# Queries and values in two PSUM banks taken in turn, the output product behind the values, and another order in the head

**Profile.** One profiled execution on the slowest core, in us unless ns is written; L12 is line 12 of the kernel. 1 busy time (PEld: TensorE's weight loads), 2 busy tenths in 40 slices (PEclk: granted clock), 3 DMA queues, 4 the chain that ended last, 5 costly groups with the idle time before them and its releaser, 6 DMA issues. The chain is left out here.

```text
span 662.3 us, 10800 instructions
## 1 busy us (share of the span) xinstructions
PE 528.5 (80%) x2652; PEld 403.6 (61%) x2660; DVE 449.3 (68%) x1390; ACT 364.3 (55%) x992; POOL 283.2 (43%) x289
## 2 busy tenths in 40 slices
PE   5857698877899999999989889997850899999700
PEld 4522155445677777777867678986730688888500
DVE  3564978587968788777665675557631488888748
ACT  2688784664778668684645646654510355455300
POOL 2133554445665356564046117105444155555600
PEclk9986588998999999999999899999985799999955
DMA  7221657654422113200972009501267357897385
GB/s 246 67 68 25 177 169 206 193 183 163 164 96 96 31 67 96 95 1 4 310 224 74 4 2 324 194 1 69 75 197 218 113 169 240 269 297 238 100 364 214
DMA packets 88602, 96.74 MB, mean 146 GB/s; under 512 B 7234, under 2 KB 80602, under 8 KB 87530
## 3 DMA queue, kind: packets, MB, share of 16 engines
q1 hardware_dynamic: 77498, 75.66, 37.3%
q0 software_dynamic: 6144, 17.34, 7.1%
q10 hardware_dynamic: 4912, 3.17, 1.8%
HBM read 60.20 MB, written 35.78 MB: 145 GB/s over the span
## 5 line engine op out<-in xcount | busy, mean ns | idle before, releaser
L954 PE MATMUL ps<-big 128*128 128x256 f32 (+6 forms) x1856 | 439.7, 377 | 62.2 <-ACT big L850 24.8
L954 PEld LDWEIGHTS ps<-big 128*128 128x128 f32 (+2 forms) x1864 | 302.8, 183 | 154.2 <-ACT big L850 32.8
L595 POOL TENSOR_TENSOR big<-big 128x512 f32<-128x512 f32 x64 | 86.7, 1355 | 139.7 <-DVE big L1461 108.1
L630 POOL DMA_INDIRECT dispatched<-big x64 | 62.2, 972 | 84.8 <-DVE big L1657 49.8
L844 ACT ACTIVATE big<-big 128x256 f32<-128x256 f32 x128 | 57.9, 500 | 65.1 <-DVE big L1580 64.7
L659 POOL DMA_INDIRECT expert_out<-big x64 | 61.4, 959 | 56.2 <-issue 43.0
L1569 DVE CUSTOM_DVE_ANT_0 big<-ps,big 128x256 f32<-128x256 f32 x128 | 49.0, 420 | 48.9 <-PE ps L954 45.9
L833 ACT ACTIVATE big<-big 128x256 f32<-128x256 f32 x128 | 63.4, 499 | 2.3 <-DVE big L1569 2.1
L751 ACT ACTIVATE big<-big 128x255 f32<-128x255 f32 x128 | 56.9, 498 | 1.8 <-issue 0.9
L934 ACT ACTIVATE big<-ps 128x256 f32<-128x256 f32 x64 | 24.5, 383 | 41.2 <-PE ps L1313 40.8
L954 PE MATMUL ps<-big,ident 128*128 128x512 f32 x68 | 46.5, 773 | 0.6 <-POOL big L595 0.3
(11 more groups left out here) (199 smaller groups left out, 643.4 us busy)
## 6 DMA issues: line engine op xcount, KB each, us to landing
dispatched<-initrec SPq DMA_DIRECT2D x8, 1092.0 KB, 9.0
big<-dispatched SPq DMA_DIRECT2D x32, 273.0 KB
big<-state_rows SPq DMA_DIRECT2D x16, 512.0 KB, 5.4
expert_out<-zeros SPq DMA_DIRECT2D x8, 1024.0 KB, 7.6
big<-in_L_ffn_w_gate SPq DMA_DIRECT2D x32, 256.0 KB, 5.2
big<-in_L_ffn_w_up SPq DMA_DIRECT2D x32, 256.0 KB, 5.4
big<-in_L_ffn_w_down SPq DMA_DIRECT2D x32, 256.0 KB, 5.4
big<-expert_out SPq DMA_DIRECT2D x3, 2048.0 KB, 14.1
```

The costliest lines, as they stand in the source:

```text
L595: pool.tensor_tensor(place, hst[s % 2], c_row(s), ALU.mult).then_inc(prod_done, 1)
L630: pool.indirect_dma_start(xg_dram, bass.IndirectOffsetOnAxis(loc[:, (2 * b + h) % 4, i:i + 1], 0), rec[:, (2 * b + h) % 4, :], None).then_ ...
L954: mm = lambda o, a, b, s, e, **k: pe.matmul(o, a, b, start=s, stop=e, **k)
```

**Timings so far.**

- median of 3 runs: 665.09 us
- profiled execution, its time and its span: 664.02 us, 662.3 us
- busy: TensorE, VectorE, ScalarE, GpSimd: 80%, 68%, 55%, 43%
- 0 to 20 us: TensorE busy, granted clock: 10.87 us, 1.00
- 20 to 40 us: 17.74 us, 1.00
- 60 to 100 us: 30.17 us, 0.66
- 200 to 240 us: 37.16 us, 1.00
- 240 to 280 us: 39.32 us, 1.00
- 400 to 440 us: 38.65 us, 1.00
- 480 to 520 us: 13.88 us, 0.64

**Reference program.**

```python
x = x + tanh(g_xattn[0]) * mamba(ctx, layernorm(x))      # conv, x_proj, dt softplus, scan over 16 states
x = x + tanh(g_ffn[0])   * ternary_mlp(layernorm(x))     # ternary weights, relu^2 quantized to 8 bits
x = x + tanh(g_xattn[1]) * attention(layernorm(x), ctx)  # 16 heads of 128, 8 kv heads, mask, softmax
x = x + tanh(g_ffn[1])   * moe(layernorm(x))             # 64 experts, top 8, capacity 128
...
q = (text_hidden @ Wq).reshape(B, T_text, N_HEADS, HEAD_DIM).transpose(0, 2, 1, 3)
...
scores = jnp.einsum('bhtd,bhsd->bhts', q, k) / scale
attn = jax.nn.softmax(scores, axis=-1)
out = jnp.einsum('bhts,bhsd->bhtd', attn, v)
return out.transpose(0, 2, 1, 3).reshape(B, T_text, N_HEADS * HEAD_DIM) @ Wo
```

**Patch.** Queries (Q) and values (PV) had a PSUM bank each, 1 and 3. Now both banks hold a half for each, and unit t takes bank 1 or 3 by its parity. q_proj(t) waits until pv_evac(t-6) is done, pv(t) until q_evac(t+4) and pv_evac(t-2) are. att_out(t-4) is issued after pv(t-3). In the head, ScalarE no longer makes the tanh and the copies of the later tokens ahead of the SiLU, TensorE turns the small weights ahead of the convolution, VectorE copies them ahead of the layer norm's sums, the table of the exponential is loaded after the SiLU, and the mask is made in step 16 instead of the head.

```diff
-        S_PS, Q_PS, PT_PS, PV_PS = bank(0), bank(1)[:, 0:L], bank(2), bank(3)[:, 0:L]
+        S_PS, PT_PS = bank(0), bank(2)
...
+        q_place = lambda t: bank(1 + 2 * ((t + 1) % 2))[:, 0:L]
+        pv_place = lambda t: bank(1 + 2 * ((t + 1) % 2))[:, L:2 * L]
...
@@ ScalarE, head
-            act.wait_ge(ld_vec, 96)
-            act.activation(tg[:, :], gates[:, :], ACT.Tanh).then_inc(tanh_done, 1)
             act.preload_act_table(ACT.Silu)
             act.wait_ge(ctxT_ps, 1)
             act.activation(ctxT[:, 0, NTAP - 1:], bank(0)[:, 0:L], ACT.Copy).then_inc(ctxT_sb, 1)
             act.wait_ge(inT_ps, 2)
             act.activation(inT[:, 1].rearrange("p j c -> p (j c)"), bank(2), ACT.Copy).then_inc(inT_sb, 1)
-            act.wait_ge(ctxT_ps, 3)
-            act.activation(ctxT[:, 1, NTAP - 1:], bank(5)[:, 0:L], ACT.Copy).then_inc(ctxT_sb, 1)
-            act.activation(ctxT[:, 2:4, NTAP - 1:], v2(bank(4), 2), ACT.Copy).then_inc(ctxT_sb, 1)
...
+            act.wait_ge(ld_vec, 96)
             conv_silu(0)
+            act.preload_act_table(ACT.Exp)
+            act.wait_ge(ctxT_ps, 3)
+            act.activation(ctxT[:, 1, NTAP - 1:], bank(5)[:, 0:L], ACT.Copy).then_inc(ctxT_sb, 1)
+            act.activation(ctxT[:, 2:4, NTAP - 1:], v2(bank(4), 2), ACT.Copy).then_inc(ctxT_sb, 1)
             xdbl_evac(0)
+            act.activation(tg[:, :], gates[:, :], ACT.Tanh).then_inc(tanh_done, 1)
             middle(0)
             step_abs(0)
             step_exp(0)
@@ TensorE, head: the turns of the small weights stood behind those of the later tokens
+            pe.wait_ge(ld_small, 16 * 3)
+            for e in range(ND):
+                pe.transpose(bank(3)[:, e * NPROJ:(e + 1) * NPROJ], xp_n[0:NPROJ, e * P:(e + 1) * P],
+                             ident[0:NPROJ, 0:NPROJ])
+                pe.transpose(bank(3)[0:RANK, 128 + e * P:128 + (e + 1) * P], dtp_n[:, e], ident[:, :])
+                ins = pe.transpose(bank(3)[:, 384 + e * NE:384 + (e + 1) * NE], gate_n[0:NE, e * P:(e + 1) * P],
+                                   ident[0:NE, 0:NE])
+            ins.then_inc(smallT_ps, 1)
             def conv(g, e):
...
@@ TensorE, attention
-                wait(pe, q_sb, t)
+                wait(pe, att_sb, t - 5)
                 if b < NB - 1:
...
@@ in pv(t)
                 pe.wait_ge(pT_sb, t + 1)
-                wait(pe, att_sb, t)
+                pe.wait_ge(q_sb, min(t + 5, NU))
+                wait(pe, att_sb, t - 1)
                 for c in range(2):
-                    ins = mm(PV_PS, ctxn[:, 2 * b + c], pT[t % 2][:, c], c == 0, c == 1)
+                    ins = mm(pv_place(t), ctxn[:, 2 * b + c], pT[t % 2][:, c], c == 0, c == 1)
...
@@ in the loop
-                if 0 <= t - 4 < NU:
-                    att_out(t - 4)
                 if k + 2 < LATE:
                     state_rows(k + 2)
                 elif LATE <= k + 1 < NS:
                     state_rows(k + 1)
                 if 0 <= t - 3 < NU:
                     pv(t - 3)
+                if 0 <= t - 4 < NU:
+                    att_out(t - 4)
@@ VectorE
+            dve.wait_ge(smallT_ps, 1)
+            dve.tensor_copy(flat(xpT), bank(3)[:, 0:ND * NPROJ])
+            dve.tensor_copy(dtpT[0:RANK, :], bank(3)[0:RANK, 128:384])
+            dve.tensor_copy(flat(gateT[:, :, :]), bank(3)[:, 384:384 + ND * NE]).then_inc(smallT_sb, 1)
             dve.wait_ge(ld_x, 16)
...
-            masks()
             first_rest(0)
...
+                elif k == 16:
+                    masks()
```

More of the change, by code:

```diff
@@ L838, in q_evac @@
                 wait(act, s_ps, t - 1)
-                act.activation(qTh[t % 2], Q_PS, ACT.Copy).then_inc(q_sb, 1)
+                act.activation(qTh[t % 2], q_place(t), ACT.Copy).then_inc(q_sb, 1)
             def norm(t):
@@ L849, in pv_evac @@
                 wait(act, ao_ps, t - 1)
-                act.activation(attT[t % 2], PV_PS, ACT.Copy).then_inc(att_sb, 1)
+                act.activation(attT[t % 2], pv_place(t), ACT.Copy).then_inc(att_sb, 1)
             def rT_evac(b, h):
@@ L988, in _ @@
             ins.then_inc(ctxT_ps, 1)
[L989 to L996, removed]
             def project(g):
@@ L1166, in q_proj @@
                 pe.wait_ge(xT3_sb, b + 1)
-                wait(pe, q_sb, t)
+                wait(pe, att_sb, t - 5)
                 if b < NB - 1:
                     for c in range(ND):
-                        ins = mm(Q_PS, mabs[:, parts[0][0], c], xT[b % 2][:, c], c == 0, c == 1)
+                        ins = mm(q_place(t), mabs[:, parts[0][0], c], xT[b % 2][:, c], c == 0, c == 1)
                 else:
@@ L1173, in q_proj @@
                         for c in range(ND):
-                            ins = mm(Q_PS[:, n * P:(n + 1) * P], mabs[:, h, c], xT[b % 2][:, c, a * P:(a + 1) * P],
+                            ins = mm(q_place(t)[:, n * P:(n + 1) * P], mabs[:, h, c], xT[b % 2][:, c, a * P:(a + 1) * P],
                                      c == 0, c == 1)
@@ L1373, in _ @@
             ins.then_inc(ln1_stats, 1)
[L1374 to L1377, removed]
             dve.wait_ge(ld_vec, 96)
```

**Effect.** Run time went up by 2.4%.

The changed kernel took 682.28 us (median, 680.98 to 683.18), the kernel before beside it 665.67 us. The ratio is 1.0245, interval [1.0181, 1.0308]: slower by 16.6 us. The forecast was 677 us, 665 to 690.

A forecast was written before the change was run, and what follows sets the result against it. The prediction took TensorE as the bound where the output product moves, busy over 90% of most slices. From 665 us it added 16 for the attention's new waits and took off 4 net for the head: 677 us, range 665 to 690.

The forecast's parts named there:

- That TensorE would stand behind the query product in each step with nothing between: Attention, bare steps: TensorE waits from the query product's end, just before 419.17, until about 419.6, then reloads weights.
- The size of one stop, 0.5 to 0.6 us: Attention: each step's stop behind the query product, weight reload included, was put at 0.5 to 0.6 us.
- How many steps pay: Attention, 64 steps: some 18 hidden by an MLP product, about 25 bare costing 14 us, 21 former waiters costing 8 us.
- the deduction of 6 us: Attention: some stops fall where other waits end later, so 16 of the 22 us were counted.
- The head, 5.5 us gained: Head: convolution 3 us earlier, first SiLU under it, one table load out of the chain; gain about 5.5 us.
- The mask gives back 1.5 us: Scan: the mask, moved from the head to where VectorE is nearly full, costs 1.5 us of the head's gain.
- The sum: Whole kernel: 665 + 16 - 4 = 677 us, range 665 to 690; slower by over 1% had chance 0.72.
- The strongest way to the other side: Attention: something other than TensorE's order paces steps; new wait costs 3 us at most, about 661 us; no separate chance given.

**Why the prediction was right in sign and size, and where its terms were off.**

**The main cause.** With queries and values in one bank, the values product of a step must wait until ScalarE has copied out the queries of the unit four further on, and these are produced by the query product, which stands just before it on TensorE. In the old order the output product stands between the two and covers the copy. Moving it behind the values product laid the wait bare. Neither half costs anything by itself, under the same new head: the new order with separate banks took 658.96 us, the shared banks in the old order 658.95, neither of the two 658.62. Both together took 682.28 us, and adding only a wait for the query copy to the old order, with separate banks, took 687.58. The last one shows that the wait is enough by itself when it stands directly behind the query product.

**That TensorE would stand behind the query product in each step with nothing between.** Right. In a bare step (one in which no other work of TensorE lies between the query product and the values product) it stopped 0.52 us until the query copy had ended, and the step went from 3.92 us to 4.68.

**The size of one stop, 0.5 to 0.6 us.** Right for the gap, too small for what it cost the step: 0.76. The step that failed was to count only the gap. The 20 instructions took 3.65 us as one stream and 1.06 + 2.83 = 3.89 us in two pieces (8 and 12); the 0.24 us of overlap lost at the cut comes on top of the 0.52.

**How many steps pay.** The forecast had some 25 bare steps at 0.55 us, 14 us, and 21 steps that had waited for ScalarE's copy of the values product at 0.38, 8 us, and it cut these 22 us to 16 for slack elsewhere. The changed kernel, laid beside the one with shared banks and the old order, interval by interval between query copies, lost 24.7 us: 21 of 63 intervals grew by 0.64 to 0.78 us (15.1 us), 22 by 0.14 to 0.40 (5.8 us, on average 0.26 where 0.38 was forecast), 16 by nothing, and the other four by 3.8 us together. The stops of the first two groups, 20.9 us, are near the 22 that were counted (fewer and dearer full ones, cheaper small ones); the deduction of 6 us was wrong. Some slack was there (four steps that had waited 0.4 to 0.9 us for that copy grew by nothing), but not that much. Nor did work between the two products hide the copy throughout: steps with a state row there still went from 5.30 us to 5.95, and of twelve steps with an MLP product there (the forecast had some 18, all hidden) nine grew by 0.14 to 0.28 us and only the three with the longest product by nothing.

**The clock, which the forecast left out.** In two of those four intervals, 1.98 and 1.97 us longer, TensorE's granted clock fell to 0.50 (1.2 GHz) for about 3.4 us in the changed kernel and stayed at 1.00 in the one with the old order; 8 matmuls of the second took 3.65 us in place of 1.99. The stop itself was 0.3 us longer in each, so the clock stands for about 3.4 us of the 24.7 (an estimate: twice 1.98 less 0.3). The other two (-1.54 and +1.42 us) hold one such stretch in either kernel, at different places, and nearly cancel. Shortly before it fell TensorE had stood 2.43 and 2.73 us, against 2.10 and 2.41 us where it stayed full; but in the kernel with the new order alone it also stayed full after 2.98 us. So why it fell is not shown, nor how often it does, with one trace of each kernel. The slowdown as a whole is not the clock: its mean over the four runs of the changed kernel was 0.908 to 0.913, over those with either half alone 0.903 to 0.915.

**The head, 5.5 us gained.** Right: the first scan started 6.3 us earlier. With the head alone, and the attention as before, it started 5.7 us earlier and the kernel went from 664.25 to 658.62 us, 5.6 us.

The move of the table load worked because tanh and the exponential need no load between them. The Trainium skill, page "ScalarE: Activation LUTs", section "Table sets: the hidden batching unit", lists both in one set. The trace agrees: one load of 1.28 us at 14.26, tanh at 16.84 and the exponential at 19.09 without another.

**The mask gives back 1.5 us.** Wrong: it gave back nothing. The forecast said that VectorE is nearly full in the scan; but in the very step that the mask went to, VectorE had waited 3.31 us for the sums of the first batch element, and the mask's 3.3 us lie in that hole. Scans 15 to 18 took 11.66 us before and 11.67 after.

**The sum.** 665 + 16 - 4 = 677 was predicted; the attention lost 23.3 us by the times (682.28 against 658.95 with the old order) and 24.7 us by the trace up to the last query copy, and the head gained 5.6. Both terms were too small, the attention's by 7 to 9 us and the head's by nearly 2. That these two errors partly cancel, so that 682.28 us lies only 5 above the forecast, is luck.

**The strongest way to the other side**, that something else paces the steps and the new wait falls into slack, did not come about: in bare steps the period was the sum of TensorE's own instructions, 3.92 us before and with either half of the change alone, and the stop lengthened it by 0.76 us.

Why the values product must wait at all is not something these runs could show, as no kernel left the wait out.

**What to carry to other kernels.**

When an instruction is moved earlier to escape one wait, list every wait it has in its new place, with the time each is released on the other engine; here a wait for a copy that was already done was exchanged for one on a copy that could not start before the instruction just ahead had ended. Two tensors in one PSUM bank need independent work between the write of the one and the write of the other; here the 1.03 us of an output product was enough to make the wait free. When small work is moved onto a busy engine, look for that engine's waits at the exact step it goes to, and not at its busy share.

**What was not expected of the hardware.**

A stop of TensorE costs more than its gap: 0.52 us of standing still lengthened the step by 0.76 us, as 20 instructions took 0.24 us longer in two pieces than as one stream. In steps with a state row it was a gap of 0.41 us for 0.65 us of step.

The releaser named by the profile was not the one that counted. In the changed kernel's trace, 26.3 us of TensorE's waits in the attention are laid to VectorE's copy of the transposed probabilities. But in a bare step that copy ended at 440.11 us and the query copy at 440.26, and the next weights were loaded from 440.33 on. In the kernel with separate banks and the old order, in which only the wait for the query copy was added, the same cut is booked to the query copy, 37.6 us in 41 stops (150 to 505 us).

Two stretches of 3.4 us at half the granted clock, which the kernel with the old order did not have there, cost the changed kernel about 1.7 us each (an estimate from the two longer intervals), a little more than two bare stops do.
